# Gates applied in the expert loop, and the order and moments of the mixing stage changed, in a one-core hybrid block

**Trace summary.** The page is one execution under the profiler, slowest core; times in us unless marked ns, Lnnn a source line. Parts: engine busy times, 40 slices in busy tenths (PEclk is TensorE's granted clock), DMA queues, the critical chain, the costliest instruction groups (busy, mean ns, idle before and its releaser), DMA issues.

```text
span 1165.3 us, 19612 instructions
## 1 busy us (share of the span) xinstructions
PE 805.3 (69%) x4462; PEld 647.0 (56%) x4463; DVE 707.5 (61%) x2518; ACT 594.8 (51%) x1656; POOL 794.4 (68%) x1131
## 2 busy tenths in 40 slices
PE   3688888866069999994356656765510999999910
PEld 1466766655059999984123333443310899998810
DVE  4598898865525555542177888778850455545437
ACT  2787676652023343331588888887610434333325
POOL 2007788776738888888310788898786588888850
PEclk9897788765579999998578788877755999999965
DMA  6023323222446666651212333311373566666439
GB/s 185 19 57 89 91 88 93 66 73 64 116 116 185 183 180 183 180 164 37 94 50 73 93 104 100 99 58 36 91 196 97 168 180 179 185 179 182 121 114 327
DMA packets 159969, 142.62 MB, mean 122 GB/s; under 512 B 17539, under 2 KB 132876, under 8 KB 159792
## 3 DMA queue, kind: packets, MB, share of 16 engines
q1 hardware_dynamic: 121744, 70.98, 22.0%
q10 hardware_dynamic: 20448, 37.23, 10.5%
q0 software_dynamic: 17728, 33.88, 8.8%
HBM read 93.47 MB, written 50.37 MB: 123 GB/s over the span
## 4 chain that ended last, share of the span: by engine, by line
PE 36%; POOL 18%; DVE 15%; ACT 12%; issue 10%; DMA 6%; DVEq 0%; SPq 0%; POOLq 0%; ACTq 0%; another core or an unknown queue 0%
PE banks L1008 12%; POOL result_dram L525 7%; PE banks L1028 6%; POOL queue_dram L513 6%; POOL spacer L501 5%; PE banks L891 4%; PE banks L917 3%; DVE stats L1181 3%; ACT hmix L613 2%; PE banks L905 2%; PE banks L1063 2%; DMA result_dram<-ytile,result_row 2%; PE banks L1064 2%; DMA out<-xmid 2%; ACT qkv L748 2%
## 5 line engine op out<-in xcount | busy, mean ns | idle before, releaser
L513 POOL DMA_INDIRECT queue_dram<-hffn,place_i x256 | 290.3, 1134 | 158.6 <-remote 115.9
L525 POOL DMA_INDIRECT result_dram<-ytile,result_row x284 | 279.1, 983 | 85.1 <-issue 38.4
L1008 PE MATMUL banks<-xt,tile_up 128*128 128x256 f32 x1136 | 273.2, 384 | 7.9 <-DVE gated L1316 7.9
L706 ACT ACTIVATE gated<-banks,tile_bias 128x256 f32<-128x256 f32 x284 | 119.1, 470 | 247.3 <-PE banks L1008 215.0
L1008 PEld LDWEIGHTS banks<-xt,tile_up 128*128 128x128 f32 x1136 | 207.6, 193 | 31.9 <-issue 6.4
L1316 DVE SCALAR_TENSOR_TENSOR gated<-banks,tile_bias,gated 128x256 f32<-128x256 f32 x284 | 124.3, 479 | 118.8 <-ACT gated L706 116.5
L501 POOL MEMSET spacer<- 128x256 f32 x540 | 183.5, 340 | 0.2
L1028 PE MATMUL banks<-wdown_sb,gated 128*128 x1136 | 150.2, 276 | 1.9 <-DVE ytile L1324 1.9
L1028 PEld LDWEIGHTS banks<-wdown_sb,gated 128*128 128x128 f32 x1136 | 138.5, 192 | 2.5 <-issue 2.3
L891 PE MATMUL banks<-k_sb,hmix 128*128 128x128 f32 x128 | 29.9, 379 | 126.1 <-ACT hmix L613 97.1
L1305 DVE SCALAR_TENSOR_TENSOR result_row<-xtile,expert_all 128x2 int32<-128x2 f32 x142 | 31.1, 219 | 133.6 <-DMA result_dram<-ytile,result_row 87.3
(11 more groups left out here) (200 smaller groups left out, 1567.5 us busy)
## 6 DMA issues: line engine op xcount, KB each, us to landing
tile_up<-w_up ACTq DMA_DIRECT2D x142, 256.0 KB
xtile<-queue_dram SPq DMA_DIRECT2D x142, 130.0 KB
qkv<-result_dram SPq DMA_DIRECT2D x24, 512.0 KB, 4.7
x_dram<-xres SPq DMA_DIRECT2D x32, 256.0 KB, 3.3
result_dram<-ytile,result_row POOLq DMA_INDIRECT x284
xin<-x SPq DMA_DIRECT2D x16, 256.0 KB, 4.6
xold<-x SPq DMA_DIRECT2D x16, 256.0 KB, 4.3
queue_dram<-hffn,place_i POOLq DMA_INDIRECT x256, 2.4
```

The lines of the kernel that those rows point to most:

```text
L513: nc.gpsimd.indirect_dma_start(queue_dram, bass.IndirectOffsetOnAxis(ap=place_i[s][:, at:at + 1], axis=0), hffn[s][c][:, j, :], None).then ...
L525: nc.gpsimd.indirect_dma_start(result_dram, bass.IndirectOffsetOnAxis(ap=result_row[i % SLOTS][:, h:h + 1], axis=0), ytile[i % SLOTS][:, h ...
L706: last = nc.scalar.activation(gated[i % GSLOTS][:, h, :], ps_up[i % 2][:, h, :], ACT.Silu, bias=tile_bias[i % STEP][:, h:h + 1])
L1008: last = nc.tensor.matmul(ps_up[i % 2][:, h, :], tile_up[i % WSLOTS][:, h * P:(h + 1) * P], xt[i % 2][:], start=True, stop=True)
```

**Old kernel.**

| what | us |
|---|---|
| median of 3 runs | 1164.99 (1163.61 to 1165.31) |
| the profiled execution's own time | 1167.15 |
| its span | 1165.3 |
| PE matmul busy | 805.3 |
| POOL busy | 794.4 |
| DVE busy | 707.5 |
| ACT busy | 594.8 |

**Computes.**

```python
x = x + attn_a(layernorm(x))     # linear attention, 16 heads of 8
x = x + ffn(layernorm(x))        # mixture of experts
x = x + attn_b(layernorm(x))     # RWKV time mixing over each sequence
x = x + ffn(layernorm(x))        # the same experts again

def ffn(x):
    s = x @ Wr.T + br
    w = softmax(s)
    idx = top_k(s + biases, 2)
    val = take_along_axis(w, idx); val = val / val.sum(-1, keepdims=True)
    h = x @ Wl1[n] + bl1[n]                       # for every expert n
    y[n] = (silu(h[:, :256]) * h[:, 256:]) @ Wl2[n] + bl2[n]
    return sum over the two chosen n of val[n] * y[n]

def attn_b(x):
    xx = x shifted by one token
    k, v, r = (x * mix_i + xx * (1 - mix_i)) @ W_i.T    # i = k, v, r
    return (sigmoid(r) * wkv(w, u, k, v)) @ Wo.T
```

**Change tried.** A token's row in the queue grows from 130 to 131 words, the last being the difference of the scores of its second and first choice. In the experts the gate of a row is 0.5 * (1 + tanh(side * difference)), with side +0.5 or -0.5; the result is halved with the bias (stored halved) and then multiplied by 1 + tanh. The results in DRAM are then already weighed, and the gate calculation in `plan`, the gate products on ScalarE and their buffers go. In mixing, the adds move from GpSimd to VectorE. The moments of the mixed rows (`xres`) come from ScalarE's copies out of PSUM, with sums, and from squares about the mean, with sums, in place of VectorE's `bn_stats` and `bn_aggr`. The inverse deviations of the next sequence are taken at the start of the step. The second routing's scatters have no spacers. In the loop the order of scans, scales, choice, keys and ranks changes.

```diff
-ROW_W = D + 2
+ROW_W = D + 3
 # GpSimd
-            def scatter(m, s):
+            def scatter(m, s, spread=True):
...
-                            space(at, BT * TOPK)
+                            if spread:
+                                space(at, BT * TOPK)
...
-            for b in (1, 2):
-                for c in range(HALVES):
-                    combine(c, b, b % 2)
-            sums(3, 1)
-            with pool.Fori(0, 2) as n:
-                sums(n * 2 + 4, 0)
-                scatter(n * 2 + (1 + BATCH), 1)
-                sums(n * 2 + 5, 1)
-                scatter(n * 2 + (2 + BATCH), 0)
-            sums(BATCH, 0)
-            for b in range(BATCH - 3, BATCH + 1):
-                scatter(b + BATCH, b % 2)
+            with pool.Fori(0, BATCH // 2) as n:
+                scatter(n * 2 + (1 + BATCH), 1, spread=False)
+                scatter(n * 2 + (2 + BATCH), 0, spread=False)
             experts(SECOND)
 # ScalarE, experts
                 def silu_up(t, i):
                     act.wait_ge(bias_ready, done(f, t))
+                    act.wait_ge(side_ready, done(f, t))
+                    for h in range(XPARTS):
+                        nc.scalar.activation(share[i % SLOTS][:, h:h + 1], side[i % SLOTS][:, h:h + 1], ACT.Tanh, scale=xtile[i % SLOTS][:, h, D + 2:D + 3])
                     act.wait_ge(up_ready, done(f, t))
...
 # ScalarE, mixing
+            def empty_routed(b):
                 for c in range(HALVES):
                     copy_turned(c, b + BATCH, h2_turned, ps_half[c], hffn_t[c][:], h2t_ready)
+            def squares_routed(b):
+                begin()
+                for c in range(HALVES):
+                    act.wait_ge(var2_ready[c], b + BATCH)
+                    for j in range(TPC):
+                        last = nc.scalar.activation(tiles4(hmix_t[c][:])[:, j, :], xres[c][:, j, :], ACT.Square, bias=neg_mean2[c][:, j:j + 1],
+                                                    accum_out=xres_sq[c][:, j:j + 1])
+                settle(last)
             def deviations_routed(b):
                 for c in range(HALVES):
-                    inverse_deviations(c, b + BATCH, var2_ready, moment2, rstd2, rstd2_ready)
+                    nc.scalar.activation(rstd2[c][:], xres_sq[c][:], ACT.Abs_reciprocal_sqrt, bias=ln_eps[:, 0:1], scale=1.0 / D).then_inc(rstd2_ready[c], 1)
-            def mixing(b, s, before, routed=True, ahead=True, weighed=True):
+            def mixing(b, s, before, routed=True, ahead=True):
...
+                if ahead:
+                    for c in range(HALVES):
+                        inverse_deviations(c, b + (1 + BATCH), var_ready, moment, rstd, rstd_ready)
                 if routed:
                     deviations_routed(b - 1)
...
                 invert(b)
-                if weighed:
-                    weight(b + 2)
+                if routed:
+                    empty_routed(b - 1)
                 if ahead:
                     clamp_past(b + 1)
                 for c in range(HALVES):
                     act.wait_ge(mixed_ready[c], b)
                     act.wait_ge(x_stored[c], (b + BATCH) * 16)
-                    nc.scalar.activation(xres[c][:], tiles4(ps_half[c]), ACT.Copy).then_inc(xres_ready[c], 1)
+                    for j in range(TPC):
+                        last = nc.scalar.activation(xres[c][:, j, :], tiles4(ps_half[c])[:, j, :], ACT.Copy,
+                                                    accum_out=xres_sum[c][:, j:j + 1])
+                    last.then_inc(xres_ready[c], 1)
                 if ahead:
                     exponentials(b + 1)
+                squares_routed(b)
 # TensorE, mixing
                     keys(0, b + 1)
+                    keys(1, b + 1).then_inc(k_ready, 1)
                 pe.wait_ge(er_ready, b)
                 if routed:
-                    turn_for_router(0, b + (BATCH - 1), 1 - s)
-                if ahead:
-                    keys(1, b + 1).then_inc(k_ready, 1)
-                if routed:
-                    turn_for_router(1, b + (BATCH - 1), 1 - s)
+                    for c in both:
+                        turn_for_router(c, b + (BATCH - 1), 1 - s)
                     scores(b + (BATCH - 1))
...
-                    project(ps_v, 1, (0,))
-                if routed:
-                    ranks(b + (BATCH - 1))
-                if ahead:
-                    project(ps_v, 1, (1,)).then_inc(v_ready, 1)
+                    project(ps_v, 1).then_inc(v_ready, 1)
                     for c in both:
                         pe.wait_ge(xres_ready[c], b + BATCH)
                         last = project(ps_r, 2, (c,))
                     last.then_inc(r_ready, 1)
+                if routed:
+                    ranks(b + (BATCH - 1))
 # VectorE, experts
                     nc.vector.scalar_tensor_tensor(result_row[slot][:], xtile[slot][:, :, D + 1], expert_all[:, bass.ds(n * STEP + i, 1)],
                                                    xtile[slot][:, :, D], ALU.is_equal, ALU.add)
+                    nc.vector.tensor_scalar(side[slot][:], xtile[slot][:, :, D + 1], expert_all[:, bass.ds(n * STEP + i, 1)], -0.5,
+                                            ALU.is_equal, ALU.add).then_inc(side_ready, 1)
...
+                def apply_gate(i, added):
+                    need(added)
+                    nc.vector.scalar_tensor_tensor(ytile[i % SLOTS][:], share[i % SLOTS][:, :, None].to_broadcast([P, XPARTS, D]), 1.0,
+                                                   ytile[i % SLOTS][:], ALU.add, ALU.mult).then_inc(ytile_ready, 1)
                 def steps(n, left):
...
-                        add_bias(n, i, e[i])
+                        added = add_bias(n, i, e[i])
                         if i + 3 < left:
                             place_rows(n, i + 3)
                         if i + 4 < left:
                             take_bias(i + 4, e[i + 4])
+                        apply_gate(i, added)
 # VectorE, mixing
+            def sums(b, s, reused=True):
+                added = []
+                for c in both:
+                    if reused:
+                        dve.wait_ge(summed[c], b - 2)
+                    dve.wait_ge(x_loaded[c], b * 16 + 16 * BATCH)
+                    dve.wait_ge(results_in[c], b * 16)
+                    y = back_x[c].rearrange("p (j k) d -> p j k d", k=TOPK)
+                    added.append(mark(nc.vector.tensor_tensor(xsum[s][c][:], xin[c][:], y[:, :, 0, :], ALU.add)))
+                for c in both:
+                    need(added[c])
+                    y = back_x[c].rearrange("p (j k) d -> p j k d", k=TOPK)
+                    nc.vector.tensor_tensor(xsum[s][c][:], xsum[s][c][:], y[:, :, 1, :], ALU.add).then_inc(xsum_ready[c], 1)
...
                 weighted_values(b)
-                scans = states(b)
+                num_done = numerator(b)
+                if ahead:
+                    scales_in(b + (1 + BATCH))
+                den_done = denominator()
                 if routed:
                     scales_for_experts(b + (BATCH - 1))
-                if ahead:
-                    scales_in(b + (1 + BATCH))
-                outputs(b, *scans)
+                outputs(b, num_done, den_done)
...
                 if routed:
                     choose(b + (BATCH - 1), SECOND, 1 - s, before)
+                if two_ahead:
+                    sums(b + 2, s)
+                    way_in_moments(b + 2, s)
                 for c in both:
                     dve.wait_ge(xres_ready[c], b + BATCH)
-                moments(xres, stats2, moment2, var2_ready)
+                    nc.vector.tensor_scalar(neg_mean2[c][:], xres_sum[c][:], -1.0 / D, None, ALU.mult).then_inc(var2_ready[c], 1)
                 if routed:
                     place(b + (BATCH - 1), 1 - s)
-                if two_ahead:
-                    way_in_moments(b + 2, s)
 # VectorE, final sums
-                for j in range(TPC):
-                    last = nc.vector.scalar_tensor_tensor(final_out[i][:, j, :], y[:, j, 0, :], gate_all[:, chunk * TPC + j, 0:1],
-                                                          final_x[chunk][:, j, :], ALU.mult, ALU.add)
-                last.then_inc(final_first, 1)
+                nc.vector.tensor_tensor(final_out[i][:], y[:, :, 0, :], final_x[chunk], ALU.add).then_inc(final_first, 1)
                 dve.wait_ge(final_first, chunk + 1)
-                dve.wait_ge(final_weighted, chunk + 1)
                 nc.vector.tensor_tensor(final_out[i][:], final_out[i][:], y[:, :, 1, :], ALU.add).then_inc(final_ready, 1)
```

More of the change, by code:

```diff
@@ L115, in program @@
         exp_decay = sb("exp_decay", [P, 1])
+        table_there = sb("table_there", [P, 1])
         mix_left = sb("mix_left", [P, 3])
@@ L142, in program @@
         rstd2 = halves("rstd2_", [P, TPC])
+        xres_sum, xres_sq, neg_mean2 = halves("xres_sum", [P, TPC]), halves("xres_sq", [P, TPC]), halves("neg_mean2_", [P, TPC])
         hffn_t = halves("hffn_t", [P, CHUNK])
```

(85 more changed lines are left out.)

11 lines of the change are left out of this document (1 added, 10 removed).

**Estimate beforehand.** The prediction took the mixing loop of VectorE and ScalarE, with GpSimd lagging behind, to bound the kernel where the change acts. Its sum was 1165 - 44 (last scatter) - 4 (final sums) + 4 (experts) = 1121 us, range 1102 to 1143 us.

**Outcome.** Change in run time: +0.31%.

The changed kernel takes 1169.59 us (median of 12, 1167.73 to 1170.95), beside 1165.44 us for the kernel before. The ratio is 1.0031, 95% interval 1.0021 to 1.0041: slower by 0.31%, where 1121 us was predicted. Its profiled execution took 1168.49 us, of which the trace spans 1166.6 us.

A forecast was written before the change was run, and what follows sets the result against it.

The forecast's parts named there:

- the 44 us: Mixing stage: the last scatter was to start near 849 instead of 893 us, about 44 us earlier.
- seven equal turns: Mixing loop: a fall of about 2.7 us was counted for each of seven sequences, 19 us in all.
- The loop should fall by about 2.7 us, 19 us over seven sequences.: Mixing loop of VectorE and ScalarE, 34.2 us per sequence: work removed and added should shorten it by about 2.7 us.
- Without GpSimd's lag the last sequence no longer waits, the last places should come near 832 us: End of mixing: GpSimd was taken to lag; without that, the last sequence's `hffn` buffer wait, about 7 us, should go.
- One batch of scatters at 1.13 us each.: Behind the last places of mixing: one batch at 0.97 us plus the issue gap per scatter, adding 18 us.
- "About 4 us" on the way in.: Way into the mixing stage: losing a product pass and slow GpSimd adds should save about 4 us.
- Below GpSimd's pace; I allow 4 us: Experts: VectorE about 2.5 us and ScalarE 1.8 us per tile, below GpSimd's 2 x 1.475 us; 4 us allowed.
- The final sums give about 4 us more.: End of the kernel: the final sums, without ScalarE, should save about 4 us.
- The way to the other side.: Experts: VectorE's SBUF pass slows 284 indirect DMAs, costing 74 us, kernel near 1195 us; chance of slower 0.06.

**Why the prediction was wrong.**

**The main cause.** The change was to bring the last scatter of the mixing stage forward by 44 us. It came 1.9 us earlier. The largest single cause is that the moments of the mixed rows went onto the engine that closes the loop. From the copies to `xres` to the next sequence's inverse deviations the chain runs on ScalarE alone; the change took 4.8 us of gate products out at a place where other work filled the time, and put 3.08 us of squares and 1 us of split copies into this chain. With the moments back on VectorE and all else as changed, a sequence took 31.6 us instead of 34.1 and the kernel 1154.7 instead of 1169.6 us, 11 us below the kernel before. No other single edit gained as much. This step alone turns the predicted gain into a loss, and it does not explain the whole miss of 49 us: with the moments and also the order of ScalarE's copies put back the kernel took 1149.8 us, and the last scatter started at 872.0 us, 23 us earlier than in the kernel before. The other half of the 44 us rested on a misread queue and on seven equal turns where there are none, both below. The 0.3% by which the kernel got slower is what remained of gains on the way in (5.4 us) and at the tail (12.2 us) after three costs: the squares in the loop, the later copies, and a ring in the experts.

**"The loop should fall by about 2.7 us, 19 us over seven sequences."** This step failed. It summed work removed and added on each engine and did not follow which instruction waits for which. Measured: 34.3 us before, 34.1 after. Its own terms, 4.8 us removed and 2.4, 1 and a net 0.6 us added, come to 0.8 us if they stand in a row, and it does not say how they give 2.7. The removed products ran on ScalarE between the inversion and the clamps (two activations that limit the exponents). In their place TensorE's scores (2.0 us) and residual matmuls (3.5 us) came behind the inversion, since ScalarE's copies of the turned rows were moved behind it. Putting these copies back alone gave 9 us (1160.6 us), none of it in the steady loop, where a second path through the same squares is as long; 6.5 us of it came between the fifth and the seventh sequence. Nor are there seven equal turns: in the kernel before the first five sets of places came 34.1 to 34.6 us apart, the last three 30.9, 23.1 and 20.3 us.

**"Without GpSimd's lag the last sequence no longer waits, the last places should come near 832 us", and the last scatter 44 us earlier.** The lag was misread. In the kernel before, the scatters of the sixth sequence started at 820.15 us, one us after their places at 819.15 us: GpSimd was up to date then. The row of scatters after it is long because the last three sets of places came 23 and 20 us apart, and the batches of the sixth and seventh sequence took GpSimd 27 and 24 us, so the last batch began 8.8 us after its places. Leaving the spacers out of the kernel before, and nothing else, brought the last scatter forward by 11.8 us and gave 9 us, not 44. The wait of 7.1 us for the row buffer of the last sequence was a wait for the batch of the sixth, which had started on time. It shrank to 4.4 us without the spacers, and with the faster loop (moments and copies put back in the changed kernel) it was again 6.6 us and the last places stood at 848.7 us. In the changed kernel itself this wait is gone, yet the last places stand at 867.7 us, 5 us later than before.

**"One batch of scatters at 1.13 us each."** Mis-sized: 0.96 us busy plus a gap of 0.30 us make 1.26 us; the gap of about 0.16 us that 1.13 implies is the one between a spacer and a DMA. Behind the last places of the changed kernel stood 6.3 us of the batch before and then one batch, 25.2 us to the start of the last scatter instead of 17. Those two sets of places came only 15 us apart, so 32 scatters ran in a row from 853.5 us.

**"About 4 us" on the way in.** Right at first: from the last result scatter to the first `hmix` 12.5 us instead of 17.9. It was lost before the first places, which came 86.1 instead of 80.9 us after that `hmix`. With the moments back on VectorE it was 81.4 us, with the copies alone put back 84.8 us, so here too the moments are the larger part.

**"Below GpSimd's pace; I allow 4 us" for the experts.** The two stages grew by 3.4 and 2.6 us, 6.0 together against 4 allowed. The size was near by luck, as the reason was wrong. VectorE and ScalarE do have slack as sums. But tanh waits for VectorE's side operation, silu stood behind tanh, and VectorE's gate product waits for silu before the next side operation: a ring of 2.92 us a tile beside GpSimd's 2.95. The median pace of a tile did not rise, but 12 or 13 of 70 tiles took 3.06 us or more, where the kernel before had one such tile. With tanh behind silu, the same work took 210.0 and 210.9 us a stage instead of 213.0 and 212.2, beside 209.6 in the kernel before; the last 0.4 and 1.3 us are not explained.

**"The final sums give about 4 us more."** Measured 1.0 us from the last result scatter to the end. Each chunk at the end still takes 8.5 us in the chain of waits, in both kernels: a store of 5.9 us, the adds, and the issue. The adds got shorter (1.40 instead of 1.85 us), SyncE's part ahead of the store longer; why, no run here shows.

**The way to the other side.** It had the experts' indirect DMAs slowed from 983 to 1244 ns. They stayed at 983 ns. The kernel got slower by another way, which was not named.

**What to carry to other kernels.**

Work moved to an engine with idle time still lengthens the loop if it lands in that engine's stretch of the chain: follow one turn of the loop through the chain of waits and put the added instructions into it before adding up savings. When a per-tile step gets a side calculation, keep it out of the ring between two engines; here it was enough to put it behind the long instruction instead of ahead of it. A queue at the end of a stage is a backlog only if the work was ready earlier: compare the start of each batch with the time at which its input was written.

**What the runs showed of the hardware.**

The longest indirect DMAs on GpSimd lie beside runs of VectorE operations with two SBUF operands. Timeline of the changed kernel, POOL and DVE; in all five full turns of the loop the DMA at this place took 4.29 or 4.30 us:

```profile
665.06 1.22 DVE L1440 TENSOR_TENSOR rope_c<-expo,den 128x1024 f32<-128x1024 f32 x1
665.08 4.30 POOL L508 DMA_INDIRECT queue_dram<-hffn,place_i  x1 [0.30 <-issue]
666.19 1.22 DVE L1442 TENSOR_TENSOR rope_c<-rope_c,rope_s 128x1024 f32<-128x1024 f32 x1
667.33 1.22 DVE L1444 TENSOR_TENSOR rope_c<-rope_c,expo 128x1024 f32<-128x1024 f32 x1
668.58 1.23 DVE L1447 SCALAR_TENSOR_TENSOR rope_c<-rope_s,rope_c 128x1024 f32<-128x1024 f32 x1
```

The DMA took 4.30 us instead of 0.96 and ended at 669.38 us, 0.8 us after the third of these operations and within the fourth. With the spacers put back into the changed kernel, the same stretch held DMAs of 2.93, 1.97, 1.78 and 1.91 us instead. On the mean the spacers have no one effect: between 600 and 800 us it is 1396 ns with them and 1342 without in the changed kernel, 1244 with them and 1381 without in the kernel before. The long DMAs slowed no chain in the loop of the changed kernel, since GpSimd still waited about 8 us for the places in each turn. The Trainium skill, page "SBUF — State Buffer", section "Who interferes with whom", says of `tensor_tensor` that with both inputs in SBUF it contends with GpSimd's reads, and that the DMAs of its own probe were not stalled by it. The trace bears on this: 4.30 us against 0.96 us speaks for a stall, as far as spans on GpSimd can be trusted. No experiment here took VectorE's operations away to prove it.

The Trainium skill, page "ScalarE: Activation LUTs", section "What ACT_TABLE_LOAD costs", gives about 1283 ns for the load and about 2.66 us with the drain for every change of set. The trace agrees with the load, 1.28 us. The drain does not show in the mixing loop, where a change of set took no more than the load on the chain: load at 715.60 us, exponentials at 716.89 us. In the experts tanh and silu of every tile ran on with no load between them after the first silu of a stage.
